# First cross attention: the squares of the projected tokens are summed on ScalarE, head by head, in place of a reduce on VectorE

## The chip, the cores and the metric

One core of one Trainium2 chip runs the whole kernel, a decoder of two layers. The metric is the time of one execution in microseconds (us), taken on the device. The engines of the core are named as in the profile: PE (TensorE), DVE (VectorE), ACT (ScalarE), POOL (GpSimd) and SP (SyncE). They run side by side and wait for each other through semaphores.

## The reference, cut to what matters

The change lies in the cross attention of the first layer. Tokens `q` (16 batches of 256 tokens, 256 wide) attend to a context of the same shape; there are 8 heads of 128.

```python
def proj(t):
    x = layer_norm(t, ln_g, ln_b) @ w_in.T
    return x.reshape(Qd, Nd, H, D).transpose(2, 0, 1, 3)
f_q, f_k, f_v = (proj(q), proj(k), proj(v))
dots = jnp.einsum('hqnd,hqmd->hqnm', f_q, f_k)
qn = jnp.linalg.norm(f_q, axis=-1)
kn = jnp.linalg.norm(f_k, axis=-1)
cosine_sim = dots / (qn[..., :, None] * kn[..., None, :])
q_var = jnp.var(f_q, axis=-1, ddof=1)
k_var = jnp.var(f_k, axis=-1, ddof=1)
q_ratio = 2.0 * jnp.minimum(q_var, 1.0) / (q_var + 1.0)
k_ratio = 2.0 * jnp.minimum(k_var, 1.0) / (k_var + 1.0)
var_component = jnp.einsum('hqn,hqm->hqnm', q_ratio, k_ratio)
mixed = cw * cosine_sim + vw * cov_component + ww * var_component
out = jnp.einsum('hqnm,hqmd->hqnd', mixed, f_v)
```

For every token and head the kernel needs the sum of the 128 projected values and the sum of their squares: the second gives the norm, and both together the variance.

## The kernel before

The function is `l0_cross_batches`. A batch has four sides (`SIDES`): two tiles of 128 context tokens (sides 0 and 1) and two of 128 query tokens (sides 2 and 3). A side is 128 partitions by 1024 columns (`INNER`), eight heads of 128 columns (`HD`).

PE runs jobs of fixed kinds in a fixed order and leaves each in one of eight PSUM banks. The order of a turn of batch b is written out in `FRONT` and `BACK`:

- F (8 jobs, two to a side) projects the tokens of batch b + 1; two F jobs come first, then O (the output of batch b - 1), then the other six.
- A (3 jobs) multiplies keys with values per head, X and Y transpose the normalised tokens of batch b + 2, G (four jobs, two of them early and two late) transposes the queries, T and R carry the variance part, B (4 jobs) multiplies A with the output weights.
- Ahead of T (L1245) PE waits until ACT has copied all three A banks (`drained["A"]`, L1242).

DVE (`front`, L1384) empties each F bank into `f` with the bias added (L1388). After the second F bank it normalises the tokens of the batch after next, runs `scale` for the batch before (a chain of nine small steps, L1406 to L1416, then the scaled keys `g`, L1424) and `back` (the output O, L1446 to L1452). From side 1 on it reduces, after each pair of F banks, the squares of the side before to eight sums (`squares`, L1381), and at the end those of the last side. Then come `tokens` (L1461) and the lower parts of G and B (L1431), each behind a cast of ACT.

ACT (`front`, L1310) squares a side as soon as both of its banks are emptied, into one of two buffers `sq` (L1314); it waits there until DVE has reduced the side two earlier. After the four sides of batch b + 1 it runs `back` of batch b (L1325): the three copies of A with their `s_diag` parts (L1330, L1331), the casts of the tokens (L1308), two casts of G (L1322), the square root of the sums (`norms`, L1318), the copies of T and R, four casts of B (L1345), two more of G.

POOL (`sums`, L1181) adds up the plain sums of each head by a tree of halvings, and later scales the queries by `rnorm` (L1200). SP moves nothing in this stage before its end.

The sums of squares lie in `fsq`, one buffer for all batches. They are read by `norms` on ACT and by `scale` on DVE (L1407).

Elsewhere, and ahead of this stage, the mixing weights are worked out; there ACT squares the correlations head by head with the sum taken along (L940, `accum_out`). The same option is used in an attention further on (L1738).

Of the kernel before, what the change touches and what calls it, by code (L numbers as in the profile page):

```python
# [10 lines left out]
ALU = mybir.AluOpType  # L11
ACT = mybir.ActivationFunctionType
AXIS = mybir.AxisListType

P = 128
# [642 lines left out]
XH = 8  # L658
# [448 lines left out]
def l0_cross_batches(nc, sh, bank, early, ahead):  # L1107
# [24 lines left out]
    with ExitStack() as ctx:  # L1132
# [7 lines left out]
        g = sb("g", [P, TPB, XH, HD + 1])  # L1140
        sq = sb("sq", [P, 2, INNER])
        fsum = sb("fsum", [P, SIDES, XH])
        fsq = sb("fsq", [P, SIDES, XH])
        norm = sb("norm", [P, SIDES, XH])
        rnorm = sb("rnorm", [P, SIDES, XH])
        var = sb("var", [P, SIDES, XH])
# [12 lines left out]
        means = sb("means", [P, TPB, 2])  # L1159
        filled = {k: sem(f"{k}_filled") for k in COUNT}  # L1160
        drained = {k: sem(f"{k}_drained") for k in COUNT}
        s_norm, s_sq, s_sqrt, s_g, s_stat, s_f, s_sum, s_zero, s_fsq = (
            sem("tokens_normalised"), sem("squares_ready"), sem("norms_ready"), sem("scaled_ready"), sem("stat_step"),
            sem("front_step"), sem("sum_step"), sem("diag_cleared"), sem("square_sums_ready"))
        high = {k: sem(f"{k}_high") for k in "XYGB"}
        s_tree, s_q = sem("tree_step"), sem("queries_scaled")
# [2 lines left out]
        with nc.Block() as block:  # L1169
# [130 lines left out]
            @block.scalar  # L1300
            def _(act):
                def tokens(b):

                    if isinstance(b, int) and b >= BATCH:
                        return
                    for kind, dst in (("X", xT), ("Y", cT)):
                        act.wait_ge(filled[kind], b + 1)
                        act.copy(dst[0][:].rearrange("p k s -> p (k s)"), bank[place[(kind, 0)]][:]).then_inc(high[kind], 1)  # L1308

                def front(b, p):  # L1310
                    for side in range(SIDES):
                        wait_past(act, s_fsq, SIDES * b + side - 1)
                        act.wait_ge(drained["F"], 8 * b + 2 * side + 2)
                        act.activation(sq[:, side % 2, :], f[:, p, side, :], ACT.Square).then_inc(s_sq, 1)  # L1314

                def norms(b):
                    act.wait_ge(s_fsq, SIDES * (b + 1))
                    act.activation(norm[:], fsq[:], ACT.Sqrt).then_inc(s_sqrt, 1)  # L1318

                def turned(b, n):  # L1320
                    act.wait_ge(filled["G"], 4 * b + n + 1)
                    act.copy(gT[0][:, 2 * n:2 * n + 2, :].rearrange("p h s -> p (h s)"), bank[place[("G", n)]][:]).then_inc(  # L1322
                        high["G"], 1)

                def back(b, p, after):  # L1325
                    for n in range(3):
                        act.wait_ge(filled["A"], 3 * b + n + 1)
                        heads = min(3, XH - 3 * n)
                        o = bank[place[("A", n)]][:, 0:heads * (HD + 1)].rearrange("p (h d) -> p h d", d=HD + 1)
                        act.copy(a_sb[:, 3 * n:3 * n + heads, :], o)  # L1330
                        last = act.copy(s_diag[:].rearrange("p a b -> p (a b)")[:, 3 * n * 33:][:, 0:(heads - 1) * 33 + 1:33],  # L1331
                                        o[:, :, HD])
                        last.then_inc(drained["A"], 1)
                    tokens(b + 2)
                    turned(b, 0)
                    turned(b, 1)
                    if after is not None:
                        norms(after)
                    act.wait_ge(filled["T"], b + 1)
                    act.activation(t_sb[:], bank[place[("T", 0)]][:, 0:DIM], ACT.Copy, scale=ww[:]).then_inc(drained["T"], 1)  # L1340
                    act.wait_ge(filled["R"], b + 1)
                    act.copy(rT[:], bank[place[("R", 0)]][:, 0:SEQ]).then_inc(drained["R"], 1)
                    for n in range(4):
                        act.wait_ge(filled["B"], 4 * b + n + 1)
                        act.copy(b_sb[0][:, 2 * n:2 * n + 2, :].rearrange("p h d -> p (h d)"), bank[place[("B", n)]][:]).then_inc(  # L1345
                            high["B"], 1)
                    turned(b, 2)
                    turned(b, 3)

                act.wait_ge(s_zero, 2)  # L1350
                tokens(0)
                front(0, 0)
                tokens(1)
                norms(0)
                for b in range(2):
                    front(b + 1, 1 - b)
                    back(b, b, b + 1)
                with act.Fori(1, BATCH // 2 - 1) as pair:
                    for p in range(2):
                        front(2 * pair + (p + 1), 1 - p)  # L1360
                        back(2 * pair + p, p, 2 * pair + (p + 1))
                front(BATCH - 1, 1)
                back(BATCH - 2, 0, BATCH - 1)
                back(BATCH - 1, 1, None)

            @block.vector
            def _(dve):
# [8 lines left out]

                flat = lambda a: a.rearrange("p s h -> p (s h)")

                def squares(b, side):
                    dve.wait_ge(s_sq, SIDES * b + side + 1)  # L1380
                    dve.tensor_reduce(fsq[:, side, :], sq[:, side % 2, :].rearrange("p (h d) -> p h d", d=HD), AXIS.X,  # L1381
                                      ALU.add).then_inc(s_fsq, 1)

                def front(b, p):  # L1384
                    for n in range(2 * SIDES):
                        side, half = n // 2, n % 2
                        dve.wait_ge(filled["F"], 8 * b + n + 1)
                        dve.tensor_tensor(f[:, p, side, half * 512:(half + 1) * 512], bank[place[("F", n)]][:],  # L1388
                                          fbias[:, half * 512:(half + 1) * 512], ALU.add).then_inc(drained["F"], 1)
                        if n == 1 and not (isinstance(b, int) and b == BATCH - 1):  # L1390
                            dve.wait_ge(filled["X"], b + 1)
                            dve.wait_ge(filled["Y"], b + 1)
                            normalise(b + 1)
                        if n == 1 and not (isinstance(b, int) and b == 0):
                            scale(b - 1, 1 - p)
                            if not (isinstance(b, int) and b == 1):
                                back(b - 2, p)
                        if half == 1 and side > 0:
                            squares(b, side - 1)
                    squares(b, SIDES - 1)  # L1400

                def scale(b, p):
                    step = Steps(dve, s_f, b * F_STEPS)
                    dve.wait_ge(s_fsq, SIDES * (b + 1))
                    dve.wait_ge(s_tree, TREE_STEPS * (b + 1))
                    step.then(dve.tensor_tensor(fsum[:], fsum[:], fsum[:], ALU.mult))  # L1406
                    step.then(dve.scalar_tensor_tensor(var[:], fsum[:], -1.0 / HD, fsq[:], ALU.mult, ALU.add))  # L1407
                    step.then(dve.tensor_scalar(var[:], var[:], 1.0 / (HD - 1), None, ALU.mult))
                    step.then(dve.tensor_scalar(vden[:], var[:], 1.0, None, ALU.add))
                    step.then(dve.reciprocal(vden[:], vden[:]))  # L1410
                    step.then(dve.tensor_scalar(var[:], var[:], 1.0, 2.0, ALU.min, ALU.mult))
                    step.then(dve.tensor_tensor(ratio[:, p], var[:], vden[:], ALU.mult))
                    dve.wait_ge(s_sqrt, b + 1)
                    wait_past(dve, s_q, TPB * b)
                    step.then(dve.reciprocal(rnorm[:], norm[:]))
                    step.then(dve.tensor_tensor(rnorm[:, 0:TPB, :], rnorm[:, 0:TPB, :],  # L1416
                                                c1[:].unsqueeze(1).broadcast_to([P, TPB, XH]), ALU.mult))
                    assert step.count == F_STEPS
                    wait_past(dve, filled["A"], 3 * b)
                    for t in range(TPB):  # L1420
                        dve.tensor_copy(g[:, t, :, HD], ratio[:, p, t, :])
                        dve.tensor_copy(spread[:, p, t, :].rearrange("p (j c) -> p j c", c=VAR_STEP)[:, :, 0:2],
                                        ratio[:, p, TPB + t, :].rearrange("p (j i) -> p j i", i=2))
                        last = dve.tensor_tensor(g[:, t, :, 0:HD], f[:, p, t, :].rearrange("p (h d) -> p h d", d=HD),  # L1424
                                                 rnorm[:, t, :].unsqueeze(2).broadcast_to([P, XH, HD]), ALU.mult)
                    last.then_inc(s_g, 1)
# [2595 lines left out]
```

## Time and profile before

| | us |
|---|---|
| median of three runs | 2790.18 |
| lowest and highest | 2789.22, 2797.72 |
| the profiled execution | 2780.81 |
| its span, first to last instruction | 2779.1 |
| the first cross attention in it | about 261 to 764 |
| PE busy in the span | 2476.8 (89%) |
| DVE busy | 2053.6 (74%) |
| ACT busy | 1475.1 (53%) |
| POOL busy | 1043.9 (38%) |

The table gives shares of the whole kernel. The stage that the change touches is 18% of it and has its own limits, so it is read from the rows of that stage: how full each engine is there, what PE waits for, and in which order the instructions of PE, DVE and ACT follow each other within one turn of a batch. A start time of a timeline is in us from the start of the span.

### The profile page before, as it was taken

How to read it: one execution, taken by the hardware profiler on the slowest of the kernel's cores; microseconds unless marked ns; L12 is line 12 of the kernel's file. 1: busy time of each engine (PE TensorE's matmuls, PEld its weight loads, DVE VectorE, ACT ScalarE, POOL GpSimd, SP SyncE). 2: the span in 40 equal slices, each digit the busy share in tenths (PEclk: the TensorE clock that was granted, in tenths of full speed). 3: DMA queues.
4: the chain of work that ended last, by engine and by line, in shares of the span. 5: the costliest groups of instructions: out<-in, count | busy, mean ns of one | idle time of the engine just before them, and what ended most of it. 6: DMA issues, size and time to landing. Idle time of an engine off the chain costs nothing. (4 is left out here: it accounts for less than half of the span.)

```text
span 2779.1 us, 59250 instructions
## 1 busy us (share of the span) xinstructions
PE 2476.8 (89%) x19803; PEld 2100.1 (76%) x19803; DVE 2053.6 (74%) x4566; ACT 1475.1 (53%) x3465; POOL 1043.9 (38%) x1561
## 2 busy tenths in 40 slices
PE   6987899999868999999489999999999679999557
PEld 5865788888767999999468888888887666666423
DVE  5884899999747777777578888888876657877346
ACT  3542333433344777777355655556554337777145
POOL 3330544544311111111155555555543102444456
PEclk9988999999978999999799999999999889999679
DMA  7012000000176665665200000000000564332532
GB/s 262 0 33 91 1 1 0 0 0 0 61 273 253 223 224 219 210 220 205 89 16 17 9 14 9 13 9 13 10 1 1 157 206 127 109 110 81 180 114 75
DMA packets 146680, 252.74 MB, mean 91 GB/s; under 512 B 20903, under 2 KB 120200, under 8 KB 134480
## 3 DMA queue, kind: packets, MB, share of 16 engines
q1 hardware_dynamic: 129632, 201.38, 21.6%
q0 software_dynamic: 11936, 31.27, 3.7%
q10 hardware_dynamic: 4944, 17.96, 1.6%
q8 instruction: 92, 1.51, 0.2%
q14 instruction: 76, 0.62, 0.1%
HBM read 187.73 MB, written 64.91 MB: 91 GB/s over the span
## 5 line engine op out<-in xcount | busy, mean ns | idle before, releaser
L1738 ACT ACTIVATE a_prob<-a_s_ps,a_ntop 128x256 f32<-128x256 f32 x512 | 235.6, 473 | 304.4 <-DVE a_ntop L1823 304.4
L1791 POOL TENSOR_TENSOR a_prob<-a_prob,a_rden 128x1024 f32<-128x1024 f32 x128 | 242.5, 1895 | 304.2 <-DVE a_rden L1828 304.2
L3255 POOL DMA_INDIRECT e0x_xg<-token_rows,e_order x78 | 75.1, 963 | 386.8 <-PE e0x_t_ps L3302 344.6
L1314 ACT ACTIVATE x0b_sq<-x0b_f 128x1024 f32<-128x1024 f32 x64 | 67.8, 1060 | 279.2 <-DVE x0b_f L1388 279.2
L2528 DVE TENSOR_REDUCE x1a_top<-x1a_s_ps 128x4 f32<-128x1024 f32 x128 | 155.3, 1223 | 54.1 <-PE x1a_s_ps L2352 53.8
L2453 ACT ACTIVATE x1a_prob<-x1a_s_ps,x1a_mask_now 128x512 f32<-128x512 f32 x256 | 162.5, 691 | 57.3 <-PE x1a_s_ps L2371 55.9
L1823 DVE TENSOR_REDUCE a_ntop<-a_s_ps 128x4 f32<-128x1024 f32 x128 | 156.3, 1221 | 38.9 <-PE a_s_ps L1661 38.7
L68 PE MATMUL e0x_up_ps<-e0x_xT_high,e0x_up_w_high 128*128 128x256 f32 x624 | 181.2, 290 | 1.3 <-DVE e0x_up_w_low L3382 1.3
L68 PE MATMUL e0x_up_ps<-e0x_xT_high,e0x_up_w_low 128*128 128x256 f32 x624 | 177.9, 285 | 0.0
L68 PE MATMUL e0x_up_ps<-e0x_xT_low,e0x_up_w_high 128*128 128x256 f32 x624 | 177.8, 285 | 0.0
L68 PE MATMUL e0x_y_ps<-e0x_down_w_high,e0x_hT_low 128*128 128x256 f32 x624 | 176.8, 283 | 0.0
L68 PE MATMUL e0x_y_ps<-e0x_down_w_high,e0x_hT_high 128*128 128x256 f32 x624 | 176.8, 283 | 0.0
L68 PE MATMUL e0x_y_ps<-e0x_down_w_low,e0x_hT_high 128*128 128x256 f32 x624 | 176.8, 283 | 0.0
L1835 DVE COPY a_pT<-a_pT_ps 128x512 f32<-128x512 f32 x256 | 161.1, 671 | 0.7 <-PE a_pT_ps L1670 0.7
L1670 PE MATMUL a_pT_ps<-ident,a_prob 128*128 128x128 f32 x1024 | 140.0, 280 | 0.0
L1681 PE MATMUL a_o_ps<-a_pT,a_v 128*64 128x256 f32 x1024 | 138.8, 392 | 1.1 <-DVE a_outT_low L1839 1.1
L3396 DVE TENSOR_TENSOR e0x_hT_low<-e0x_h,e0x_hT_high 128x512 fp32r<-128x512 f32 x156 | 104.5, 690 | 38.2 <-ACT e0x_hT_high L3359 38.2
L1850 DVE SCALAR_TENSOR_TENSOR a_kqT_low<-a_fill,a1w_kq_bias,a_kqT_high 128x256 fp32r<-128x256 f32 x256 | 108.9, 477 | 31.7 <-ACT a_kqT_high L1751 31.7
L1670 PEld LDWEIGHTS a_pT_ps<-ident,a_prob 128*128 128x128 f32 x1024 | 109.6, 141 | 18.2 <-issue 1.4
L68 PEld LDWEIGHTS e0x_up_ps<-e0x_xT_high,e0x_up_w_high 128*128 128x128 f32 x624 | 121.0, 194 | 1.6 <-issue 1.6
L68 PEld LDWEIGHTS e0x_up_ps<-e0x_xT_low,e0x_up_w_high 128*128 128x128 f32 x624 | 121.1, 194 | 0.0
L68 PEld LDWEIGHTS e0x_up_ps<-e0x_xT_high,e0x_up_w_low 128*128 128x128 f32 x624 | 120.9, 194 | 0.0
(652 smaller groups left out, 8634.9 us busy)
## 6 DMA issues: line engine op xcount, KB each, us to landing
e0x_up_raw<-up_rows SPq DMA_DIRECT2D x39, 1024.0 KB, 4.8
e0x_down_raw<-down_rows SPq DMA_DIRECT2D x39, 1024.0 KB, 5.5
x_qk<-head_rows SPq DMA_DIRECT2D x384, 64.0 KB
head_rows<-x1p_rows_out SPq DMA_DIRECT2D x32, 512.0 KB, 3.8
expert_weights<-in_L_ffn_expert_w_dram SPq DMA_DIRECT2D x5, 2048.0 KB, 18.1
sorted_results<-e0x_y SPq DMA_DIRECT2D x39, 256.0 KB, 2.1
down_rows<-e0w_downT ACTq DMA_DIRECT2D x8, 1024.0 KB, 6.7
sorted_tokens<-unsent SPq DMA_DIRECT2D x12, 518.0 KB, 14.1
```

The lines of the kernel that those rows point to most:

```text
L68: last = pe.matmul(out, a[x], b[y], start=at == 0, stop=at == n - 1)
L1670: last = pe.transpose(pT_ps[n][:, j, t * P:(t + 1) * P], prob[:, h % RING, n, t, j * P:(j + 1) * P], sh.ident[:])
L1681: last = pe.matmul(o_ps[h % 2][DH * n:DH * (n + 1), 0:SEQ], v[:, j, at:at + DH], pT[:, h % 2, n, j, :], start=j == 0, stop=j == TPB - 1)
L1738: last = act.activation(prob[:, h % RING, n, t, :], s_ps[:, n, t * SEQ:(t + 1) * SEQ], ACT.Exp, bias=ntop[:, h % RING, n, t:t + 1], accum_ ...
L1791: last = pool.tensor_tensor(p, p, scale_of, ALU.mult)
L1823: dve.tensor_reduce(ntop[:, h % RING], s_ps[:].rearrange("p n (t s) -> p n t s", t=TPB), AXIS.X, ALU.max, negate=True).then_inc(s_top, 1)
L1835: dve.tensor_copy(pT[:, h % 2, n], pT_ps[n][:]).then_inc(s_pT, 1)
L1850: last = dve.scalar_tensor_tensor(kqT[1][:, number, side, :], bank[:, side * SEQ:(side + 1) * SEQ], kq_bias[:, side, number:number + 1], k ...
L2453: last = act.activation(prob[:, c % 2, j, 2 * (h % 2):2 * (h % 2) + 2, :], st_ps[:, :, j * SEQ:(j + 1) * SEQ], ACT.Exp, bias=mask_now[:, p ...
L2528: dve.tensor_reduce(dst, first_unit(phase, h)[:].rearrange("p n (t s) -> p n t s", t=TPB), AXIS.X, ALU.max).then_inc(s_max, 1)
L3255: pool.indirect_dma_start(xg[:, i % 2, t, :], None, scratch.rows[0:P * TILES, :], bass.IndirectOffsetOnAxis(ap=order[:, 2 * i + t:2 * i + ...
L3396: dve.tensor_tensor(part[1], h[:, n, :], part[0], ALU.subtract).then_inc(s_hl, 1)
```

## The change

ACT squares a side in eight instructions, one to a head, each of which also gives the sum of its 128 squares (`accum_out`) into one column of `fsq`. DVE's reduce over the squares and the semaphore `s_sq` between the two engines are gone; ACT itself counts `s_fsq`, on which `norms`, `scale` and its own reuse of `sq` wait. `fsq` becomes two buffers, one for even and one for odd batches. In ACT's `front` the wait for the emptied banks now stands ahead of the wait for the buffer.

```diff
@@ -1140,7 +1140,7 @@
-        fsq = sb("fsq", [P, SIDES, XH])
+        fsq = sb("fsq", [P, 2, SIDES, XH])
@@ -1309,13 +1309,16 @@
                 def front(b, p):
                     for side in range(SIDES):
+                        act.wait_ge(drained["F"], 8 * b + 2 * side + 2)
                         wait_past(act, s_fsq, SIDES * b + side - 1)
-                        act.wait_ge(drained["F"], 8 * b + 2 * side + 2)
-                        act.activation(sq[:, side % 2, :], f[:, p, side, :], ACT.Square).then_inc(s_sq, 1)
-
-                def norms(b):
+                        for h in range(XH):
+                            at = slice(h * HD, (h + 1) * HD)
+                            last = act.activation(sq[:, side % 2, at], f[:, p, side, at], ACT.Square, accum_out=fsq[:, p, side, h:h + 1])
+                        last.then_inc(s_fsq, 1)
+
+                def norms(b, p):
                     act.wait_ge(s_fsq, SIDES * (b + 1))
-                    act.activation(norm[:], fsq[:], ACT.Sqrt).then_inc(s_sqrt, 1)
+                    act.activation(norm[:], fsq[:, p], ACT.Sqrt).then_inc(s_sqrt, 1)
...
@@ -1375,11 +1378,6 @@
-                def squares(b, side):
-                    dve.wait_ge(s_sq, SIDES * b + side + 1)
-                    dve.tensor_reduce(fsq[:, side, :], sq[:, side % 2, :].rearrange("p (h d) -> p h d", d=HD), AXIS.X,
-                                      ALU.add).then_inc(s_fsq, 1)
@@ -1395,16 +1393,13 @@
-                        if half == 1 and side > 0:
-                            squares(b, side - 1)
-                    squares(b, SIDES - 1)
...
-                    step.then(dve.scalar_tensor_tensor(var[:], fsum[:], -1.0 / HD, fsq[:], ALU.mult, ALU.add))
+                    step.then(dve.scalar_tensor_tensor(var[:], fsum[:], -1.0 / HD, fsq[:, p], ALU.mult, ALU.add))
```

## Rows read from the trace of the kernel before

**Rows 1.** One stretch of the stage: busy us of each engine, granted PE clock, DMA.

```profile
410.00:438.00 28.00, 26.85 (x176) 23.35 (x175) 25.61 (x45) 10.65 (x23) 15.02 (x16) 1.00 0.00 0
```

**Rows 2.** Waits of PE, 260 to 760: us in total, times, longest.

```profile
PE x_bank L1245 <- ACT x0b_s_diag L1331: 17.4, 15, 2.4
```

**Rows 3.** PE's timeline: start, us, operation, count, idle before it and its releaser.

```profile
398.31 1.07 PE L1245 MATMUL x_bank<-early_x_woT,x0b_s_diag 128*32 128x256 f32 x16 [1.12 <-ACT x0b_s_diag L1331]
...
428.35 1.07 PE L1245 MATMUL x_bank<-early_x_woT,x0b_s_diag 128*32 128x256 f32 x16 [1.15 <-ACT x0b_s_diag L1331]
...
433.08 1.04 PE L1257 MATMUL x_bank<-ident,x0b_f 128*128 128x128 f32 x8
...
727.02 1.07 PE L1245 MATMUL x_bank<-early_x_woT,x0b_s_diag 128*32 128x256 f32 x16 [0.48 <-ACT x0b_s_diag L1331]
```

**Rows 4.** DVE's timeline in the same turn: the third and, later, the second F bank.

```profile
420.06 1.29 DVE L1388 TENSOR_TENSOR x0b_f<-x_bank,early_x_fbias 128x512 f32<-128x512 f32 x2
...
436.95 0.69 DVE L1388 TENSOR_TENSOR x0b_f<-x_bank,early_x_fbias 128x512 f32<-128x512 f32 x1 [0.56 <-PE x_bank L68]
```

**Rows 5.** ACT's timeline in the same turn: squares of sides 1 to 3, then copies of A.

```profile
421.38 1.07 ACT L1314 ACTIVATE x0b_sq<-x0b_f 128x1024 f32<-128x1024 f32 x1 [12.67 <-DVE x0b_f L1388]
...
426.02 1.06 ACT L1314 ACTIVATE x0b_sq<-x0b_f 128x1024 f32<-128x1024 f32 x1 [1.26 <-DVE x0b_f L1388]
426.98 0.46 ACT L1330 COPY x0b_a_sb<-x_bank 128x387 f32<-128x387 f32 x1
...
428.09 0.21 ACT L1331 COPY x0b_s_diag<-x_bank 128x2 f32<-128x2 f32 x1
```

**Rows 6.** Groups by line: busy us, mean ns of one, idle before.

```profile
L1381 DVE TENSOR_REDUCE x0b_fsq<-x0b_sq 128x8 f32<-128x1024 f32 x64 | 77.6, 1213 | 0.2
...
L940 ACT ACTIVATION_READ_ACCUMULATOR x0m_xn<-x0m_xn 128x1 f32 x8 | 1.5, 186 | 0.0
```

**Rows 7.** ACT's timeline in the stage before: squares by head with their sums.

```profile
235.33 0.31 ACT L940 ACTIVATE x0m_xn<-x0m_xn 128x128 f32<-128x128 f32 x1 [3.99 <-DVE x0m_xn L1078]
235.55 0.19 ACT L940 ACTIVATION_READ_ACCUMULATOR x0m_xn<-x0m_xn 128x1 f32 x1
235.64 0.29 ACT L940 ACTIVATE x0m_xn<-x0m_xn 128x128 f32<-128x128 f32 x1
...
236.52 1.04 ACT L2983 COPY early_x_w_nat<-x_bank 128x512 f32<-128x512 f32 x2
```

**Rows 8.** ACT's timeline in a later attention: two neighbouring activations with sums.

```profile
1501.01 0.46 ACT L1738 ACTIVATE a_prob<-a_s_ps,a_ntop 128x256 f32<-128x256 f32 x1
...
1501.46 0.47 ACT L1738 ACTIVATE a_prob<-a_s_ps,a_ntop 128x256 f32<-128x256 f32 x1
```

**Rows 9.** Timelines of ACT and DVE at the start of the stage.

```profile
280.14 1.06 ACT L1314 ACTIVATE x0b_sq<-x0b_f 128x1024 f32<-128x1024 f32 x1 [1.73 <-DVE x0b_f L1388]
281.10 0.57 ACT L1308 CAST x0b_xT_high<-x_bank 128x512 fp32r<-128x512 f32 x1
...
282.36 0.68 DVE L1461 TENSOR_TENSOR x0b_xT_low<-x_bank,x0b_xT_high 128x512 fp32r<-128x512 f32 x1
```

**Rows 10.** PE's timeline after longer gaps, in this stage and in others.

```profile
306.79 1.56 PE L1245 MATMUL x_bank<-early_x_woT,x0b_s_diag 128*32 128x256 f32 x16 [2.40 <-ACT x0b_s_diag L1331]
...
313.15 1.04 PE L1257 MATMUL x_bank<-ident,x0b_f 128*128 128x128 f32 x8
...
1381.92 0.68 PE L1694 MATMUL a_fill<-ident,a_xn 128*128 128x128 f32 x4 [2.29 <-DVE a_xn L1817]
...
2451.67 0.38 PE L2368 MATMUL x1a_s_ps<-x_qk 48*128 48x256 f32 x2 [2.12 <-issue]
```

**Rows 11.** Stretches just behind these gaps, with the columns of rows 1.

```profile
308.00:309.00 1.00, 1.00 (x7) 0.72 (x4) 1.00 (x3) 1.00 (x4) 0.92 (x2) 0.50 0.00 0
2452.17:2452.67 0.50, 0.50 (x9) 0.37 (x8) 0.06 (x1) 0.13 (x1) 0.34 (x3) 1.00 0.21 49
1382.42:1382.92 0.50, 0.17 (x2) 0.00 (x0) 0.46 (x3) 0.00 (x0) 0.00 (x0) 0.51 0.00 0
```

More of the change, by code:

```diff
@@ L1161, in l0_cross_batches @@
         drained = {k: sem(f"{k}_drained") for k in COUNT}
-        s_norm, s_sq, s_sqrt, s_g, s_stat, s_f, s_sum, s_zero, s_fsq = (
-            sem("tokens_normalised"), sem("squares_ready"), sem("norms_ready"), sem("scaled_ready"), sem("stat_step"),
+        s_norm, s_sqrt, s_g, s_stat, s_f, s_sum, s_zero, s_fsq = (
+            sem("tokens_normalised"), sem("norms_ready"), sem("scaled_ready"), sem("stat_step"),
             sem("front_step"), sem("sum_step"), sem("diag_cleared"), sem("square_sums_ready"))
@@ L1337, in back @@
                     if after is not None:
-                        norms(after)
+                        norms(after, 1 - p)
                     act.wait_ge(filled["T"], b + 1)
@@ L1353, in _ @@
                 tokens(1)
-                norms(0)
+                norms(0, 0)
                 for b in range(2):
```

## The prediction

> **What bounds the kernel now.** The change touches one stage, the first cross attention, which handles 16 batches in turns. I read the waits of TensorE in that stage first, because PE is the engine nearest to full there: in 28 us of the middle it is busy for 26.85 at full granted clock, VectorE (DVE) for 25.61, ScalarE (ACT) for 10.65 [rows 1]. The sum of PE's waits names one that comes back in every turn: L1245, the first job of batch b that needs ACT's copies of A (`s_diag`), waits 15 times, 17.4 us in all [rows 2]. The rest of PE's time it is issuing without a gap. From the start of one L1245 to the next it is 30.04 us (398.31 to 428.35), and 1.12 to 1.15 us of that is this wait [rows 3]. So PE alone would need 28.9 us a turn; the turn is 30.04 because a loop through three engines is longer than PE's own work.
>
> That loop is read from the timelines of the three engines in one turn. PE starts T (L1245) at 428.35 and, without a further wait, goes through R, B, G and the first two F jobs. DVE takes the second F bank at 436.95, having waited 0.56 us for PE, then normalises, scales and adds the output, and takes the third F bank after that; in the turn shown that is at 420.06, and one turn of 30.04 later 13.1 us after 436.95 [rows 4]. ACT, which has sat idle for 12.67 us, squares side 1 at 421.38 and side 3 at 426.02; the instruction behind it, the first copy of A, starts at 426.98, the last `s_diag` copy at 428.09, and PE's T follows [rows 5, 3]. A's matmuls are long done by then: ACT does not wait at 426.98. So the last thing that PE waits for is not DVE, however full DVE is, but the end of ACT's squares, with 1.3 us of copies behind them.
>
> Between two squares ACT idles: 421.38 to 426.98 is 5.60 us for three squares of 1.06 us, because DVE reduces a side (1.21 us) between the pairs of F banks that it empties. This is the cover that the change uses up.
>
> **The change part by part.** DVE loses L1381: 64 reduces of 1213 ns, 77.6 us [rows 6], 4.85 us a turn. None of it is followed directly by a wait of PE. What it delays is how soon sides 2 and 3 are emptied. Without it the last F banks are emptied some 2.3 us earlier (two reduces of 1.13 us from start to next start). DVE then has nothing to do until ACT's token casts, which stand behind the copies of A in ACT's queue; there its gain ends as idle time. Its other stretch of the loop, from 436.95 to the third F bank, holds no reduce and stays as long.
>
> ACT: each square of 128x1024 becomes eight of 128x128 with the sum taken along. The same form runs once before the stage, in L940: 128x128 squares with an accumulated sum, SBUF to SBUF. Its rows show that such a sum is two instructions, ACTIVATE and ACTIVATION_READ_ACCUMULATOR; the first starts at 235.33, the second head at 235.64, and the instruction behind the fourth head at 236.52 [rows 7]. So 0.31 us for a first head and 0.88 / 3 = 0.293 for each further one: a side takes 0.31 + 7 x 0.293 = 2.36 us. Bounds: below, 0.20 us a head, the time from an ACTIVATE to its read in the same rows (235.64 minus 235.55, 0.09, taken off 0.293), if the reads cost nothing here; above, L1738, 128x256 with a sum from PSUM and with a pointer bias, 0.45 us from head to head [rows 8], less 0.11 for the 128 columns fewer (1060 ns for 1024 and about 292 for 128 columns make 0.86 ns a column), so 0.34. I take 0.293: it is the same shape, function and memory.
>
> Side 0 of each front falls in ACT's idle 12.67 us and costs nothing; with that cover gone it would cost 1.3 us more per turn. Sides 1 to 3 now run back to back, since their banks are emptied every 1.2 to 1.3 us and a side takes 2.36: 3 x 2.36 = 7.08 us from 421.38 in place of 5.60. The copy of A starts 1.48 us later, T too, and since F1, DVE's chain and the next squares all follow from T, the loop is 1.48 us longer. There are 15 such turns (front 1 to 15, each ahead of a back): 15 x 1.48 = 22.2 us. PE's wait at L1245 goes from 1.15 to 2.63 us.
>
> On such a split the Trainium skill has a rule, in "Advanced Engine Details and Errata", section TRN2 Errata, The Read-Write Bubble: a memory latency stands bare between two instructions of ScalarE or VectorE, so tiles of 512 or 1024 elements keep the overhead low. It speaks against this change, and the rows agree: 2.36 us for eight pieces against 1.06 for one.
>
> The start: the last side of front 0 is squared from 280.14 on and now takes 2.36 us, so ACT's token cast starts near 282.5 instead of 281.10; the first DVE `L1461` of batch 1, until now at 282.36 behind the reduces, must wait for that cast (0.57 us) and starts near 283.15 [rows 9]. PE waits for its pair: +0.8 us, once.
>
> No other wait is added. DVE's `scale` waits for `s_fsq` as before, now counted by ACT; it comes after 436.95, some 10 us after the last square of its batch (426.02 and 1.06 us). The swapped order of the two waits of ACT's front and the second half of `fsq` cost nothing: the sums of a batch lie in their own half while the next front runs. POOL's tree needs only the emptied banks. No DMA and no queue is moved. The number of instructions on ACT in the stage grows by 64 x 15 = 960, issued while ACT would otherwise idle or in the chain priced above.
>
> **PE's clock.** The longer wait may cost more than its length. In batch 0's turn PE waited 2.40 us at L1245, and soon after the granted clock was 0.50, the 1.2 GHz level [rows 11]; from T to the second pair of G jobs it took 306.79 to 313.15, 6.36 us, against 428.35 to 433.08, 4.73 us, at full clock [rows 10, 3]. That is 1.63 us, and all of it lies in the loop. After a gap of 2.29 us the clock was 0.51 as well, after one of 2.12 it stayed at 1.00 [rows 10, 11]; the waits of 1.15 kept 1.00 [rows 1]. The forecast gap of 2.63 is on the far side of these, but with so few rows, and other work around each, I don't count on a loss in every turn. Batch 0 pays already, batch 14's turn has a shorter wait (0.48 now, 1.96 then) [rows 3], so 13 turns are open: I take 9 of them, 9 x 1.63 = 14.7 us, with 0 and 13 (21.2) as ends.
>
> **Sum.** 0.8 + 22.2 + 14.7 = 37.7 us. The profiled execution takes 2780.8 us, and would take 2818.5; the median of the runs shown is 2790.2, 9.4 us more than the profiled one, and I add the same sum to it: 2827.9, +1.35%.
>
> **The rivals.** (1) The clock never falls: 2790.2 + 23.0 = 2813. For it: gaps up to 2.12 kept the clock. Against: 2.29 and 2.40 did not. It falls every time: 2790.2 + 44.2 = 2834.
>
> (2) Faster. If a head takes less than 0.234 us, three sides take less than the 5.60 us that they have now, DVE's reduces were what spaced the squares, and the wait of PE shrinks. With 0.20 us a head, three sides are 4.8 us, the copies of A start 0.8 us earlier, 15 x 0.8 = 12 us: 2778. It can't give more than the wait itself, 17 us (2773). For it: DVE is busy nine tenths of the stage [rows 1] and the change takes 4.85 us a turn from it. Against: the eight sums of L940, each with its own read behind it [rows 6, 7]. In "ScalarE: Activation LUTs", section What ACT_TABLE_LOAD costs, the Trainium skill prices an ACTIVATE without pointers at 186 ns + 0.833 ns a column, with 93 ns of overlap between neighbours, which by estimate is 0.20 us a head without the sum's read; by that price alone this rival would hold. The rows of L940 agree with it for the ACTIVATE and put the read on top.
>
> (3) Dearer heads: at 0.34 us three sides are 8.2 us, +2.6 a turn, 39 us, and with the clock lost in all 13 turns 2851. For it: L1738 is such a form under load. Against: its reads from PSUM and its pointer.
>
> (4) The stage does not follow ACT at all (the loop has slack that the rows don't show, or PE's gap is filled): within 0.3% of 2790. Against: L1245 names ACT in all 15 turns.
>
> **How the numbers follow.** Main case, the clock lost in some turns, 2818 to 2834: 0.62. Lost in none, 2813: 0.13. Lost in all 13 or heads a little dearer, 2834 to 2845: 0.10. Heads as dear as in (3): 0.04. Faster (2): 0.07. No change (4): 0.04. The range takes in no loss with slightly cheaper heads and full loss with slightly dearer ones: 2808 to 2845. A measurement of this kernel tells about 0.3% (8 us) from no change; so slower 0.89, same 0.04, faster 0.07.
>
> **What would show it.** Right: 512 ACTIVATE of 128x128 and as many reads in the line of the squares, 0.29 us from head to head, no idle of ACT between sides 1 to 3; PE's wait at L1245 near 2.6 us in the middle turns; 31.5 us from T to T where the clock holds and 33.1 where it falls; DVE waiting about 5 us a turn for ACT's token cast. Wrong: a wait at L1245 under 1.15 us, T to T under 30 us, or a PE that waits elsewhere.

## The result and the profile after

| us | before | after |
|---|---|---|
| median of four runs each, taken together | 2789.7 | 2837.0 |
| lowest and highest | 2784.2, 2797.7 | 2833.0, 2840.8 |
| the profiled execution | 2780.8 | 2835.9 |
| DVE busy in the span | 2053.6 | 1979.1 |
| ACT busy | 1475.1 | 1560.3 |
| T to T, turns with the clock held | 30.0 | 31.4 |
| T to T, turns in which the clock falls | batch 0 only | 33.1 |

The changed kernel is slower: ratio 1.0161, 95% interval 1.0139 to 1.0184, or +47 us. The prediction gave 2827.9, or +38 us. One term of its sum was too large and one cost had no term at all, as the experiments show, so that the totals are nearer to each other than the steps are.

The first view is the page of the changed kernel: busy time of each engine, and one DMA queue (packets, MB, share).

```profile
PE 2500.7 (88%) x19803; PEld 2117.7 (75%) x19803; DVE 1979.1 (70%) x4502; ACT 1560.3 (55%) x4425; POOL 1042.5 (37%) x1561
...
q14 instruction: 99, 0.81, 0.1%
```

DVE has lost its 64 reduces and ACT has gained 960 instructions. Queue 14, which carries instructions, moved 99 packets where it moved 76 before; that row comes up again below. The same row of the kernel before:

```profile
q14 instruction: 76, 0.62, 0.1%
```

The groups of the line of the squares show that each sum is two instructions, as in L940 [rows 6, 7].

```profile
L1316 ACT ACTIVATE x0b_sq<-x0b_f 128x128 f32<-128x128 f32 x512 | 150.4, 296 | 216.4 <-DVE x0b_f L1386 216.4
...
L1316 ACT ACTIVATION_READ_ACCUMULATOR x0b_sq<-x0b_f 128x1 f32 x512 | 96.4, 188 | 0.0
```

ACT's timeline in one turn of the middle, from the first head of side 1 to the last copy of A (the same steps as [rows 5]):

```profile
563.14 0.31 ACT L1316 ACTIVATE x0b_sq<-x0b_f 128x128 f32<-128x128 f32 x1 [11.19 <-DVE x0b_f L1386]
563.36 0.19 ACT L1316 ACTIVATION_READ_ACCUMULATOR x0b_sq<-x0b_f 128x1 f32 x1
563.45 0.29 ACT L1316 ACTIVATE x0b_sq<-x0b_f 128x128 f32<-128x128 f32 x1
...
570.18 0.46 ACT L1333 COPY x0b_a_sb<-x_bank 128x387 f32<-128x387 f32 x1
...
571.28 0.17 ACT L1334 COPY x0b_s_diag<-x_bank 128x2 f32<-128x2 f32 x1
```

Sides 1 to 3 take 570.18 - 563.14 = 7.04 us, without a wait between them; they took 5.60 with the waits for DVE in between.

PE's timeline, five turns in a row, and the sum of this wait over the stage (the same as [rows 2, 3]):

```profile
442.52 1.07 PE L1245 MATMUL x_bank<-early_x_woT,x0b_s_diag 128*32 128x256 f32 x16 [2.53 <-ACT x0b_s_diag L1334]
...
473.92 1.07 PE L1245 MATMUL x_bank<-early_x_woT,x0b_s_diag 128*32 128x256 f32 x16 [2.50 <-ACT x0b_s_diag L1334]
...
507.00 1.07 PE L1245 MATMUL x_bank<-early_x_woT,x0b_s_diag 128*32 128x256 f32 x16 [2.52 <-ACT x0b_s_diag L1334]
...
538.40 1.07 PE L1245 MATMUL x_bank<-early_x_woT,x0b_s_diag 128*32 128x256 f32 x16 [2.49 <-ACT x0b_s_diag L1334]
...
571.50 1.07 PE L1245 MATMUL x_bank<-early_x_woT,x0b_s_diag 128*32 128x256 f32 x16 [2.53 <-ACT x0b_s_diag L1334]
```

```profile
PE x_bank L1245 <- ACT x0b_s_diag L1334: 36.5, 15, 2.5
```

The wait has gone from 17.4 to 36.5 us in all. From T to T there are two lengths: 31.40 (442.52 to 473.92, and 507.00 to 538.40) and 33.08 to 33.10 (473.92 to 507.00, and 538.40 to 571.50). Of the 13 turns that the prediction left open, five have the longer one (33.06 to 33.10), and the one ahead of the fifteenth T, which is shorter in both kernels, has grown by 1.3 only (28.49 to 29.81). The wait ahead of T doesn't tell the two apart: 2.50 and 2.49 ahead of long turns, 2.53 and 2.52 ahead of short ones. The granted clock does: over the 5 us from T on it is 0.66 in the long turns shown and 1.00 in the short ones. Two stretches of 1 us, each starting at most 1.6 us behind the start of a T (the seventh number is PE's granted clock, the first columns are those of [rows 1]), the first of a long turn, the second of a short one:

```profile
475.50:476.50 1.00, 1.00 (x4) 0.82 (x3) 1.00 (x3) 1.00 (x4) 0.90 (x2) 0.50 0.00 0
507.50:508.50 1.00, 1.00 (x16) 0.56 (x9) 1.00 (x2) 1.00 (x3) 1.00 (x1) 1.00 0.00 0
```

In the long turn PE runs at 1.2 GHz (0.50) for a while, in the short one at 2.4.

DVE in the turn that ends with T at 571.50, and below it the same token cast's wait in the kernel before:

```profile
561.82 3.68 DVE L1386 TENSOR_TENSOR x0b_f<-x_bank,early_x_fbias 128x512 f32<-128x512 f32 x6
...
571.96 0.69 DVE L1456 TENSOR_TENSOR x0b_xT_low<-x_bank,x0b_xT_high 128x512 fp32r<-128x512 f32 x1 [6.46 <-ACT x0b_xT_high L1308]
```

```profile
428.82 0.69 DVE L1461 TENSOR_TENSOR x0b_xT_low<-x_bank,x0b_xT_high 128x512 fp32r<-128x512 f32 x1 [0.49 <-ACT x0b_xT_high L1308]
```

In the changed kernel DVE empties the last six F banks without a reduce between them, and then waits 6.46 us for ACT's token cast, which stands behind the squares and the copies of A. The wait has grown by 5.97 us. The 4.85 us of reduces that the change took from DVE, and most of the 1.4 us by which the turn is longer, have become this wait.

Last, two of DVE's waits (us, times, longest), and where they lie in one pass of a loop that has nothing to do with this stage, the attention of the second layer:

```profile
DVE a_ntop L1818 <- issue: 8.9, 4, 2.4
...
DVE a_rden L1823 <- issue: 3.9, 4, 1.0
```

```profile
1675.11 1.22 DVE L1818 TENSOR_REDUCE a_ntop<-a_s_ps 128x4 f32<-128x1024 f32 x1 [2.16 <-issue]
1677.32 0.18 DVE L1823 RECIPROCAL a_rden<-a_den 128x4 f32<-128x4 f32 x1 [0.98 <-issue]
```

"Issue" means that DVE waited for nothing that the profile shows. The kernel before has no such waits at these instructions. They are 12.8 us in all, 3.2 in each of four passes. The two instructions are the first that DVE runs behind the branch of that loop (L1630): the loop runs five times, its branch goes back four times, and the first time it stands at 1672.2, just ahead of the wait that ends at 1675.11.

**Where the 55.1 us between the two profiled executions lie.** In the stage 30.7: 0.7 up to the first F jobs of batch 1, 1.1 from there to batch 0's A jobs (a longer stretch at half clock), 1.3 up to the first T, and 27.7 from the first T to the fifteenth. In the attention of the second layer 12.2. The rest is 3.9 ahead of the stage and about 9 in the preparation of weights behind it, less 0.9 behind that attention; the first experiment is on those.

### The profile page after: what moved, and what is told of

Read it like the earlier page. It is cut to its first block and busy times, and to the rows that moved or that the text cites. A ratio compares the mean times of both kernels' runs of the same rounds, so it can differ in the third digit from the quotient of the medians.

```text
span 2834.2 us, 60134 instructions
## 1 busy us (share of the span) xinstructions
PE 2500.7 (88%) x19803; PEld 2117.7 (75%) x19803; DVE 1979.1 (70%) x4502; ACT 1560.3 (55%) x4425; POOL 1042.5 (37%) x1561
## 5 line engine op out<-in xcount | busy, mean ns | idle before, releaser
L1316 ACT ACTIVATE x0b_sq<-x0b_f 128x128 f32<-128x128 f32 x512 | 150.4, 296 | 216.4 <-DVE x0b_f L1386 216.4
L1818 DVE TENSOR_REDUCE a_ntop<-a_s_ps 128x4 f32<-128x1024 f32 x128 | 156.0, 1219 | 45.5 <-PE a_s_ps L1656 36.5
```

The costliest lines, as they stand in the source:

```text
L1316: last = act.activation(sq[:, side % 2, at], f[:, p, side, at], ACT.Square, accum_out=fsq[:, p, side, h:h + 1])
L1818: dve.tensor_reduce(ntop[:, h % RING], s_ps[:].rearrange("p n (t s) -> p n t s", t=TPB), AXIS.X, ALU.max, negate=True).then_inc(s_top, 1)
```

## Experiments

Two theories stood after the comparison. By the first, the stage alone is what the change costs (the loop through ACT, and the clock), and all other differences are those between any two runs. By its rival, removing code from DVE costs something elsewhere too: DVE's program has 28 instructions fewer (24 reduces, which stood six times four in it, and four register instructions of their waits), so everything behind the stage lies at another place in its instruction memory. Within the stage, the theory of the prediction (the loop ends with ACT's squares; a sum costs a second instruction; PE's longer wait costs clock) stood against its own rivals: that heads are dear by themselves, that the lost reduces were what spaced the squares, that the lost clock has to do with something other than PE's waiting.

**The kernel before, once more.** No edit.

> The kernel before, unchanged, for a second trace. If the differences that the two profiles show outside the first cross attention (4 us ahead of it, 9 us in the weight preparation behind it, 12 us in the attention of the second layer) are chance, this trace differs from the first one of the same kernel by as much, some 5 to 15 us. If they come from the change, this trace has them as the first one had: no DVE wait put down to issue ahead of the row maxima of that attention, PE's wait at T 1.1 to 1.2 us, 30.03 us from T to T. Ratio 1.000.

Median 2794.26 against 2791.11 for the runs of the kernel before beside it, ratio 1.0007 (0.9993 to 1.0021). Its profiled execution took 2800.25 us, 19 more than the one shown of before, and all of that lies outside the stage: 11.5 ahead of it, 7.6 behind. The stage itself was the same:

```profile
PE x_bank L1245 <- ACT x0b_s_diag L1331: 17.3, 15, 2.4
```

So the 3.9 us that the profile after has ahead of the stage are less than the same kernel differs by there from run to run. The 9 us in the weight preparation are more than the 5.9 by which these two traces differ there, but over the ten traces of this document the stretch from the sixteenth T to the first row maximum of the second layer's attention takes 651 to 664 us, and the kernels that lack the 28 instructions stand near both ends (662.5 in the changed kernel, 651.2 in a later run). Neither difference is shown to be a cost of the change; the medians carry the cost. This run has no "issue" waits at `a_ntop`.

**DVE's code put back in its place.** The changed kernel, with as many instructions on DVE as it lost, behind the batch loop, once:

```diff
+        spare = sb("spare", [P, 28])
...
                 turned(BATCH - 1)
+                for n in range(28):
+                    dve.memset(spare[:, n:n + 1], 0.0)
                 back(BATCH - 1, 1)
```

> The changed kernel with 28 small clears added on DVE ahead of the last output of the stage, where DVE waits 7 us for PE anyway: as many instructions as DVE lost, so all later DVE code stands where it stood before. Theory, the DVE waits put down to issue in each pass of the later attention's loop (2.2 + 1.0 us, four times) come from the place of DVE's code: they vanish, about 12 us less than the changed kernel, 2825 us, ratio to before 1.012 to 1.014. Rival, they come from ACT's longer code or from the run: they stay, 2837 us, 1.016. The stage itself is as in the changed kernel: 2.5 us of wait at T, 31.4 us from T to T where the clock holds.

Median 2823.73, ratio 1.0118 (1.0095 to 1.0141): 13.3 us less than the changed kernel, though it does more; the slowest of its five runs (2826.8) is faster than the fastest of the changed kernel's four (2833.0). The "issue" waits at `a_ntop` and `a_rden` are gone, queue 14 moves 79 packets, near the 76 of before, and the stage is as it was in the changed kernel, five turns of 33.1 among it. The row of queue 14, and PE's waits from the second T to the fourteenth:

```profile
q14 instruction: 79, 0.65, 0.1%
```

```profile
PE x_bank L1246 <- ACT x0b_s_diag L1335: 32.4, 13, 2.5
```

What follows: of the 47 us, about 13 are not the work of the change but where it leaves the code behind it. What the change does by itself is 2823.7 against 2791.1, 32.6 us. (The two are 45.9 together; the runs of before beside this experiment have a median of 2791.1, 1.4 above the one in the first table.) The next runs keep these 28 instructions or the reduces themselves, but for one that has neither.

**Squares by head without their sums.** `accum_out` is taken out and `fsq` holds a constant, so the norms and variances aren't computed from the tokens; the order of the work and its waits stay.

```diff
-    last = act.activation(sq[:, side % 2, at], f[:, p, side, at], ACT.Square, accum_out=fsq[:, p, side, h:h + 1])
+    last = act.activation(sq[:, side % 2, at], f[:, p, side, at], ACT.Square)
```

> The changed kernel with the 28 clears, and its squares without the sum: the same 512 pieces of 128 columns, no read behind each; the sums are a constant. Theory, the read is what makes a head 0.29 us: a head takes 0.20, three sides 4.8 us, the copies of A start 0.8 us earlier than before, the wait at T is about 0.35 us, T to T about 29.2 us, the clock holds, 12 us less than before: 2778, ratio 0.996. Rival, the split into pieces costs that much by itself: heads near 0.29 us, wait 2.5 us, about 2825. Second rival, DVE or PE bounds the turn whatever ACT does: the wait moves elsewhere and T to T stays at 30.0, 2790.

Median 2775.18, ratio 0.9945 (0.9927 to 0.9964). ACT's timeline of one turn, and PE's T behind it:

```profile
538.10 4.90 ACT L1318 ACTIVATE x0b_sq<-x0b_f 128x128 f32<-128x128 f32 x24 [11.93 <-DVE x0b_f L1388]
542.91 0.46 ACT L1335 COPY x0b_a_sb<-x_bank 128x387 f32<-128x387 f32 x1
...
544.23 1.07 PE L1247 MATMUL x_bank<-early_x_woT,x0b_s_diag 128*32 128x256 f32 x16 [0.30 <-ACT x0b_s_diag L1336]
```

24 heads take 542.91 - 538.10 = 4.81 us, 0.200 each. PE's wait at T falls to 0.30 us and T to T to 29.15 to 29.20, with the clock held. This is the price that "ScalarE: Activation LUTs", section What ACT_TABLE_LOAD costs, of the Trainium skill gives for an ACTIVATE (0.20 us by estimate); the trace agrees with it for the instruction without a sum.

What follows: the reads of the sums are what turned a gain into a loss. A side of 1024 columns takes 1.06 us as one instruction [rows 5], 8 x 0.200 = 1.60 as eight, and 2.35 (7.04 / 3) as eight with sums. The second rival of the prediction had its mechanism right: at 0.200 us a head the change is a gain, and its 2778 us stand beside 2775 measured, with DVE's code in place.

**Sides 2 and 3 behind the copies.** The changed kernel, complete, with ACT's squares of the last two sides (and the square root that needs them) moved behind everything else of its turn:

```diff
-                def front(b, p):
-                    for side in range(SIDES):
+                def front(b, p, sides=range(2)):
+                    for side in sides:
...
                     turned(b, 1)
-                    if after is not None:
-                        norms(after, 1 - p)
...
                     turned(b, 3)
+                    if after is not None:
+                        front(after, 1 - p, range(2, SIDES))
+                        norms(after, 1 - p)
```

> The changed kernel with the 28 clears, and with the squares of sides 2 and 3 (with their sums) and the square root moved behind all of ACT's copies and casts of the turn; sides 0 and 1 stay ahead. Nothing is left out. Theory, only the squares ahead of the copies of A set PE's wait: it falls to nothing, T to T is PE's own 28.9 us, 1.1 us less than before in 15 turns: about 2773, ratio 0.994. DVE's scale then waits some 0.8 us for the late sums, which the slack of about 1.4 us at T covers. Rival, that wait is longer and DVE's chain takes the place of the squares: T to T 30 us or more, 2790 to 2805.

Median 2779.28, ratio 0.9964 (0.9951 to 0.9976). PE doesn't wait at T any more and T to T is 28.82 to 28.84, which is PE's own work. So the squares in front of the copies are the whole of the wait, though ACT does as much as in the changed kernel. DVE's `scale` now waits for the late sums (DVE's waits, 410 to 700):

```profile
DVE x0b_fsum L1403 <- ACT x0b_sq L1317: 8.2, 10, 1.9
```

That costs PE nothing in these turns. The 6 us by which the median lies above the 2773 worked out for a wait wholly gone are in the last turn, as the squares of the last batch now end late: from the fifteenth T to the sixteenth (below) are 26.19 us, where the changed kernel with DVE's code in place takes 20.36.

```profile
711.90 1.07 PE L1246 MATMUL x_bank<-early_x_woT,x0b_s_diag 128*32 128x256 f32 x16
...
738.09 1.07 PE L1246 MATMUL x_bank<-early_x_woT,x0b_s_diag 128*32 128x256 f32 x16
```

**The same, with the last batch in the old order.** A side argument keeps the last batch's four sides ahead of the copies.

```diff
-                front(BATCH - 1, 1)
-                back(BATCH - 2, 0, BATCH - 1)
+                front(BATCH - 1, 1, range(SIDES))
+                back(BATCH - 2, 0, BATCH - 1, ())
```

> As the run with the squares of sides 2 and 3 late and the 28 clears, but the last front (batch 15) squares all four sides ahead of the copies of A, since no front follows whose F jobs cover the late ones: there the late sums cost 26.2 in place of 20.4 us from T to T. Theory: these 5.8 us come back, less about 1.3 us for the longer wait at T of batch 14: 4 to 5 us less, about 2774 us, ratio 0.995 to 0.994. Rival: the end of the stage is hidden behind the weight loads that follow, and nothing changes.

Median 2774.37, ratio 0.9938 (0.9921 to 0.9955). The median fell by 4.9 us, as expected, but the trace doesn't show why: the fifteenth T now waits for its four sides,

```profile
715.79 1.93 PE L1246 MATMUL x_bank<-early_x_woT,x0b_s_diag 128*32 128x256 f32 x16 [3.79 <-ACT x0b_s_diag L1335]
```

and the last two intervals are 31.82 + 21.70 = 53.52 against 27.96 + 26.19 = 54.15. Only 0.6 us came back in the stage: what the last turn got back, the wait ahead of it took. Of the other 4.3 the cause stays open: the median came out as forecast, but not for the reason given. The intervals of the two ratios overlap, and the profiled execution of this run is the slowest of its five.

**Sides 2 and 3 late, without the 28 instructions.** This tells whether the place of DVE's code and the loop of the three engines are two separate costs:

```diff
-                for n in range(28):
-                    dve.memset(spare[:, n:n + 1], 0.0)
```

> The kernel with the late squares of sides 2 and 3, without the 28 clears: DVE's later code stands 28 instructions earlier, as in the changed kernel. Theory, the place of DVE's code makes the waits put down to issue: they are back ahead of the row maxima of the later attention, four times 2.2 + 1.0 us, about 13 us more than with the clears, 2792 us, ratio 1.001. Rival, they belong to the changed kernel's own timing: they stay away, 2779 us.

Median 2792.23, ratio 1.0003 (0.9989 to 1.0017), 13 us more than with them. The waits and the packets are back:

```profile
DVE a_ntop L1819 <- issue: 8.7, 4, 2.3
...
DVE a_rden L1824 <- issue: 4.0, 4, 1.0
```

```profile
q14 instruction: 99, 0.81, 0.1%
```

The cost is the same in a kernel whose stage runs without any wait at T, so it goes with DVE's program and not with the timing of the stage. Without a look past the stage this order would have passed for worth nothing.

**PE kept busy ahead of T.** The changed kernel with 20 transposes whose result nobody reads, ahead of PE's wait in every turn but the last two. They fill the wait and make it no shorter.

```diff
                     elif kind == "T":
+                        if not (isinstance(b, int) and b >= BATCH - 2):
+                            for i in range(20):
+                                pe.transpose(o[:, 0:P], sh.ident[:], sh.ident[:])
                         pe.wait_ge(drained["A"], 3 * (b + 1))
```

> The changed kernel with the 28 clears, and with 20 throwaway transposes of PE (some 2.2 us) ahead of its wait at T, in the turns of batches 0 to 13; they write the bank that T overwrites. ACT's chain is untouched. Theory, each fall of the clock behind the wait is worth 1.66 us and comes only from PE's idling: no fall in the stage behind T, 31.4 us from T to T in every turn in place of 33.1 in five of them, and the wait that is left at T about 0.3 us: 5 x 1.66 us and some 1.5 us for batch 0, about 10 us less than the padded kernel without the filling, 2814 us, ratio 1.008. Rival, the turns of 33.1 us have another cause (a late DVE or ACT): they stay, 2824 us.

Median 2816.62, ratio 1.009 (1.0073 to 1.0108): 7.1 us less than without the transposes, where 10 were expected. The intervals of the two ratios overlap, so what follows rests on the traces. PE's timeline in one turn, and its waits from 330 to 740:

```profile
563.60 2.35 PE L1245 MATMUL x_bank<-ident 128*128 128x128 f32 x20
...
566.29 1.07 PE L1249 MATMUL x_bank<-early_x_woT,x0b_s_diag 128*32 128x256 f32 x16 [0.35 <-ACT x0b_s_diag L1338]
```

```profile
PE x_bank L1249 <- ACT x0b_s_diag L1338: 4.0, 12, 0.4
```

T still comes when ACT lets it, 31.39 to 31.43 us apart, and now in every turn: no turn of 33.1 is left, the clock holds throughout. From the first T to the fifteenth are 437.87 us, against 447.92 with PE idle; that is 10.05 in the traces: 1.72 in batch 0's turn, which goes from 32.80 to 31.08, and 1.67 in each of the five turns. So the falls come from PE's idling, and they cost about what the prediction put on each. What decides which of the waits of 2.5 us loses the clock wasn't tried. It isn't chance from one execution to the next alone: the changed kernel with and without the 28 instructions loses it in the same five turns, those behind the third, sixth, eighth, eleventh and thirteenth T.

**Whole squares, reduces late.** The kernel before, complete, with a third buffer for the squares: DVE reduces side 0 between the F banks, and sides 1 to 3 only after it has emptied the last one. Between the emptying of sides 1 and 3 only one reduce, that of side 0, is left.

```diff
-        sq = sb("sq", [P, 2, INNER])
+        sq = sb("sq", [P, 3, INNER])
...
-                        wait_past(act, s_fsq, SIDES * b + side - 1)
+                        if side % 3 == 0:
+                            wait_past(act, s_fsq, SIDES * b + side // 3)
...
-                        if half == 1 and side > 0:
-                            squares(b, side - 1)
-                    squares(b, SIDES - 1)
+                        if half == 1 and side == 1:
+                            squares(b, 0)
+                    for side in range(1, SIDES):
+                        squares(b, side)
```

> The kernel before (whole squares on ACT, reduces on DVE, as many DVE instructions), but only side 0 is reduced between the F banks; the reduces of sides 1 to 3 stand behind the last F bank, with a third buffer of squares. Theory, what spaces ACT's squares is DVE's reduces between the banks: sides 1 to 3 then need about 4.5 us in place of 5.6, PE's wait at T falls from 1.15 to about 0.1 us, T to T 28.9 to 29.0 us, 15 us less: 2775, ratio 0.995. Rival, DVE at nine tenths of the turn is the bound: the late reduces delay its lower parts of X, G and B, PE waits there instead, and the time stays within 0.3% of before or above it.

Median 2774.27, ratio 0.9937 (0.9919 to 0.9955), faster than both kernels. ACT and DVE in one turn:

```profile
421.44 1.06 ACT L1315 ACTIVATE x0b_sq<-x0b_f 128x1024 f32<-128x1024 f32 x1 [12.66 <-DVE x0b_f L1389]
...
423.76 2.26 ACT L1315 ACTIVATE x0b_sq<-x0b_f 128x1024 f32<-128x1024 f32 x2 [1.26 <-DVE x0b_f L1389]
425.92 0.46 ACT L1331 COPY x0b_a_sb<-x_bank 128x387 f32<-128x387 f32 x1
```

```profile
422.45 2.47 DVE L1389 TENSOR_TENSOR x0b_f<-x_bank,early_x_fbias 128x512 f32<-128x512 f32 x4
424.84 3.46 DVE L1382 TENSOR_REDUCE x0b_fsq<-x0b_sq 128x8 f32<-128x1024 f32 x3
```

The copies of A start 425.92 - 421.44 = 4.48 us behind the first of the three squares, not 5.60; T to T is 28.87 to 28.90 and PE has no wait at T. The three reduces run beside the copies. Of the wait of 17.4 us [rows 2] only batch 0's is left, 1.53. From the first T to the sixteenth the trace has 423.84 us against 440.60 before, 16.8 less, and the median is 17.0 less, with the same work on the same engines: it was the place of the reduces between the banks, and not their 77.6 us, that held PE up.

## Why the prediction was right, and where it was not

Right, by its own steps:

- **What bounds the stage.** The wait of T for ACT's copies, with the squares in front of them. Two kernels that shorten what stands there, one by moving two sides behind the copies and one by moving the reduces, bring T to T to 28.8 to 28.9 us, the 28.9 that the prediction gave as PE's own work.
- **The price of a head.** 0.293 us from L940 [rows 7]; 7.04 us for three sides against 7.08 worked out. The run without sums gives the split that the rows only suggested: 0.200 for the square and 0.093 for its sum.
- **The gap and the price of a lost clock.** A wait of 2.5 us where 2.63 was given; 33.08 - 31.40 = 1.68 us in a turn that loses the clock (1.67 in each of the five, by the run with PE kept busy) against 1.63.
- **The start**, 0.7 us against 0.8, and DVE's gain, which became waiting for the token cast, 6.46 us a turn (about 5 was given).

The loop was slightly oversized: "the loop is 1.48 us longer" came out as 1.39. Squares and copies, from the first head of side 1 to T, take 7.04 + 1.32 = 8.36 us (570.18 to 571.50 for the second term) where they took 5.60 + 1.37 = 6.97 [rows 3, 5]. Over 15 turns that is 20.9 us, not 22.2.

Wrong:

- **"I take 9 of them, 9 x 1.63 = 14.7 us".** Five of the 13 open turns lost the clock: 5 x 1.67 = 8.3 us. The mechanism and its size are shown by the run with PE kept busy; the count was a choice between 0 and 13, and it was too high.
- **"No other wait is added."** This step failed. The prediction followed what each removed or added instruction does, not where the instructions behind it come to lie. In the attention of the second layer DVE waits 12.8 us for its own issue, four passes of 3.2, and the two pairs of kernels that differ in 28 instructions of DVE's program differ by 13.3 and 12.9 us in their medians.
- **The sum**, 0.8 + 22.2 + 14.7, is therefore not what was measured. By the traces it is 0.7 + 20.9 + 8.3, with 1.1 at the start that no term held, or 31.0 us; with DVE's code in place the medians give 32.6. The 12.8 come on top. That the total came near is luck, two misses of opposite sign: 6.4 too much for the clock, 12.8 not seen. The measured 2837.0 lies in the range, but in its part from 2834 to 2845, which the prediction kept for a clock lost in all 13 turns or dearer heads and gave 0.10. Neither happened: the clock fell in five turns and a head took the 0.293 given. What the main case describes is the kernel with DVE's code in place, and its 2823.7 lie between 2818 and 2834.

The second rival (faster, if a head is cheap) fell on the read of each sum, as the rows of L940 said, and the kernel without the reads shows that nothing else spoke against it. The third (0.34 us a head) and the fourth (no change) fell with 0.293 and with 36.5 us of waiting.

## What to carry to other kernels

Before moving work off a full engine, find which engine ends the wait that comes back in every turn: here it was the emptier one, and giving it more work cost 1.39 us a turn while the fuller one only waited longer. Where a split and a sum are added on ScalarE, price the sum as an instruction of its own, and try first to reorder what spaces the chain; moving three reduces behind the last bank gave 0.9937 with no work moved at all. And when instructions are taken out, look at the loops behind them in the same engine's program for waits that have no releaser, and test with as many idle instructions put back.

## What the runs showed of the hardware

Taking 28 instructions out of DVE's program put two stalls into four of the five passes of a loop far behind: 2.2 and 1.0 us, with no releaser in the profile, and queue 14 moved 99 packets of instructions rather than 76. Putting 28 others in at the stage's end took the stalls away again. The Trainium skill, in "Runtime: NRT & Kernel Launch", section Instruction fetch mechanics, says that a taken branch to code outside the two pages at hand makes the engine fetch the target before it goes on. The trace agrees with that: the stalls stand at the first two instructions behind the loop's branch (L1630), in the four passes that begin with a jump back, with more instruction traffic. That the fetch is their cause is argued from this; that the place of the code is, is shown by the two pairs of kernels, and by the kernel before, which branches as often without a stall.

Waits of PE of the same length, 2.48 to 2.53 us, ahead of the same work, lost the clock in five turns and kept it in seven; one of 2.28 kept it too. A rule by the length of the gap, as the rows of before seemed to offer (2.12 kept it, 2.29 lost it), doesn't hold between these.

The read of an accumulated sum shows as 188 ns in the trace but lengthens the step from head to head by 0.093 us only, since the first half of it runs beside the square in front of it (563.65 to 563.74, when that square ends and the next begins): busy times of such pairs can't be added.
